# A four-layer graph network on eight cores: one activation for the leaky relu of the heads, and another hand-over from the heads to the output layer

### What does this kernel compute?

```python
def _layernorm(x, axis=-1, eps=1e-05):
    m = jnp.mean(x, axis=axis, keepdims=True)
    v = jnp.var(x, axis=axis, keepdims=True)
    return (x - m) / jnp.sqrt(v + eps)

def _L1_gnn_ref(flow_x, graph, Wh, bh, W_out, b_out):     # 1024 nodes, 64 features, 8 heads of 128
    NEG_INF = -1e+16
    def gat_layer(x, graph, W, b):
        h = x @ W
        s = jnp.einsum('bnd,bmd->bnm', h, h) * graph
        s = jnp.where(s == 0.0, NEG_INF, s)
        a = jax.nn.softmax(s, axis=2)
        return jnp.einsum('bnm,bmd->bnd', a, h) + b
    heads = jax.vmap(lambda W, b: gat_layer(flow_x, graph, W, b))(Wh, bh)
    H, B, N, D = heads.shape
    cat = jnp.moveaxis(heads, 0, 2).reshape(B, N, H * D)
    x = jax.nn.leaky_relu(cat, negative_slope=0.01)
    out = gat_layer(x, graph, W_out, b_out)
    return jax.nn.leaky_relu(out, negative_slope=0.01)

x = _layernorm(x + _L0_gnn_ref(...), axis=-1)
x = _layernorm(x + _L1_gnn_ref(x, adj, ...), axis=-1)
x = _layernorm(x + _L2_gnn_ref(x, adj, ...), axis=-1)
x = _layernorm(x + _L3_gnn_ref(x, adj, ...), axis=-1)
```

### Which lines change?

Leaky relu is one Prelu activation with the bias `k.bh`, in place of a Relu and an Identity with prepared biases; GpSimd copies `cat` where it added two parts. The reciprocals of chunk 14, too, are turned by TensorE and copied by ScalarE and pass through no DMA; chunk 14's product with the head's weights takes `att` in plain fp32. The outputs of chunks 14 and 15 stay in `k.last`, and their product with the output weights is accumulated in PSUM on top of the fold of `k.acc`, in the banks `S_ps[1]`, which heads and output layer now share. The first half of the split into `hi_lo` and `lo_hi` is done in the heads block. `rows_of` in the output layer takes two matmuls for each tile. The two VectorE multiplications that prepared the biases in the first layer are gone.

```diff
-            for c in range(CHUNKS - 1):
+            for c in range(CHUNKS - 2):
                 wait(sp, rb_in, 16 * (c - 1))
                 wait(sp, att_done, c - 1)
                 sp.wait_ge(r_ready, c + 1)
...
-                c = (s - 12) // 4
-                if s % 4 == 0 and 0 <= c < CHUNKS - 1:
+                c = CHUNKS - 1 if s == SLOTS + 6 else (s - 12) // 4
+                if s % 4 == 0 and 0 <= c < CHUNKS - 2:
...
-                c = CHUNKS - 1
                 if s == SLOTS + 2:
 
-                    pe.wait_ge(r_ready, c + 1)
                     pe.wait_ge(s_taken, item(HEADS - 1, NT - 1) + 1)
-                    for q in range(4):
-                        last = pe.transpose(last_row[:, tile(q)], rden[c % 2][:, q:q + 1].broadcast_to([128, 128]), k.ident[:, :])
-                    last.then_inc(row_f, 1)
+                    pe.wait_ge(acc_done, CHUNKS - 3)
+                    pe.matmul(h_ps[:, HALVES[0]], k.two[:, :], k.acc[:, HALVES[0]], start=True, stop=False)
                 if s == SLOTS + 6:
 
-                    pe.wait_ge(pos_done, 1)
-                    t_free(pe, h2_item(c - 1))
-                    pe.matmul(t_bank(h2_item(c - 1))[0:F, :], k.w_out[:, c // 2, :], pos[:, :], start=True, stop=False)
-                    pe.wait_ge(z_done, c)
-                    pe.matmul(t_bank(h2_item(c - 1))[0:F, :], k.w_out[:, c // 2, :], leak[:, :], start=False, stop=True).then_inc(h2_done, 1)
+                    pe.wait_ge(z_done, CHUNKS - 1)
+                    pe.matmul(h_ps[:, HALVES[0]], k.w_out[:, HEADS - 1, :], k.last[0][:, :], start=False, stop=True).then_inc(h_first, 1)
+                if s in (SLOTS + 4, SLOTS + 6):
+
                     pe.wait_ge(att_done, c + 1)
                     t_free(pe, z_item(c))
                     pe.matmul(t_bank(z_item(c))[:, :], k.w_twice[:, c // 2, :], att[:, :], start=True, stop=True).then_inc(z_filled, 1)
+                if s in (SLOTS, SLOTS + 2):
+
+                    n = (s - SLOTS) // 2
+                    c = CHUNKS - 2 + n
+                    pe.wait_ge(r_ready, c + 1)
+                    pe.wait_ge(s_taken, item(HEADS - 1, NT - 2) + 1)
+                    for q in range(4):
+                        last = pe.transpose(last_row[n][:, tile(q)], rden[c % 2][:, q:q + 1].broadcast_to([128, 128]), k.ident[:, :])
+                    last.then_inc(row_f, 1)
...
-            c = CHUNKS - 1
-            pe.wait_ge(pos_done, 2)
-            t_free(pe, h2_item(c))
-            pe.matmul(t_bank(h2_item(c))[0:F, :], k.w_out[:, c // 2, :], last_pos[:, :], start=True, stop=False)
+            pe.wait_ge(acc_done, CHUNKS - 2)
+            pe.matmul(h_ps[:, HALVES[1]], k.two[:, :], k.acc[:, HALVES[1]], start=True, stop=False)
             pe.wait_ge(z_done, CHUNKS)
-            pe.matmul(t_bank(h2_item(c))[0:F, :], k.w_out[:, c // 2, :], last_leak[:, :], start=False, stop=True).then_inc(h2_done, 1)
+            pe.matmul(h_ps[:, HALVES[1]], k.w_out[:, HEADS - 1, :], k.last[1][:, :], start=False, stop=True)
...
-                    act.activation(last_rB[:, :], last_row, ACT.Copy).then_inc(row_wide, 1)
+                if s in (SLOTS, SLOTS + 3):
+                    n = s // (SLOTS + 3)
+                    act.wait_ge(row_f, n + 1)
+                    act.activation(last_rB[n][:, :], last_row[n], ACT.Copy).then_inc(row_wide, 1)
                 c = CHUNKS - 1 if s == SLOTS + 6 else (s - 12) // 4
+                if s == SLOTS + 6:
+                    act.wait_ge(h_first, 1)
+                    act.activation(k.hi_lo[0:64, HALVES[0]], h_ps[:, HALVES[0]], ACT.Copy).then_inc(split_hi, 1)
                 if s == SLOTS + 6 or (s % 4 == 0 and 0 <= c < CHUNKS - 1):
 
                     act.wait_ge(z_filled, c + 1)
-                    to_pos, to_leak = (pos, leak) if c < CHUNKS - 1 else (last_pos, last_leak)
-                    if c < CHUNKS - 1:
-                        wait(act, summed, c)
-                    first = act.activation(to_pos[:, :], t_bank(z_item(c))[:, :], ACT.Relu, bias=k.bias_parts[:, c // 2, 0:1],
-                                           scale=LEAK_UP)
-                    if c >= CHUNKS - 2:
-                        first.then_inc(pos_done, 1)
-                    act.activation(to_leak[:, :], t_bank(z_item(c))[:, :], ACT.Identity, bias=k.bias_parts[:, c // 2, 1:2],
-                                   scale=LEAK).then_inc(z_done, 1)
+                    if c < CHUNKS - 2:
+                        wait(act, cat_done, c)
+                    act.activation((cat if c < CHUNKS - 2 else k.last[c % 2])[:, :], t_bank(z_item(c))[:, :], ACT.Prelu,
+                                   bias=k.bh[:, c // 2:c // 2 + 1], alpha=LEAK).then_inc(z_done, 1)
+                if s == SLOTS + 6:
+                    act.wait_ge(split_hi, 1)
+                    act.activation(k.lo_hi[64:128, HALVES[0]], k.hi_lo[0:64, HALVES[0]].bitcast(F32), ACT.Copy)
...
-            for c in range(CHUNKS - 1):
...
-                if c == CHUNKS - 2:
-                    break
                 pool.wait_ge(z_done, c + 1)
-                wait(pool, cat_done, c)
-                pool.tensor_tensor(cat[:, :], pos[:, :], leak[:, :], ALU.add)
                 wait(pool, h2_done, c - 1)
-                pool.tensor_tensor(cat_hi[c % 2][:, :], pos[:, :], leak[:, :], ALU.add).then_inc(summed, 1)
+                pool.tensor_copy(cat_hi[c % 2][:, :], cat[:, :]).then_inc(summed, 1)
                 pool.wait_ge(summed, c + 1)
                 pool.tensor_tensor(cat_lo[c % 2][:, :], cat[:, :], cat_hi[c % 2][:, :].bitcast(F32), ALU.subtract).then_inc(cat_done, 1)
...
-                    if c == CHUNKS - 1:
-                        dve.wait_ge(row_wide, 1)
-                        dve.tensor_tensor(att[:, :], O_ps[:, :], last_rB[:, :], ALU.mult).then_inc(att_done, 1)
+                    if c >= CHUNKS - 2:
+                        dve.wait_ge(row_wide, c - CHUNKS + 3)
+                        dve.tensor_tensor(att[:, :], O_ps[:, :], last_rB[c % 2][:, :], ALU.mult).then_inc(att_done, 1)
                         return
...
-                if s >= SLOTS + 8:
-                    c = s - SLOTS - 8 + CHUNKS - 2
-                    mine = k.acc[0:F, HALVES[c % 2]]
-                    dve.wait_ge(h2_done, c + 1)
-                    dve.wait_ge(acc_done, c - 1)
-                    dve.tensor_tensor(mine, t_bank(h2_item(c))[0:F, :], mine, ALU.add).then_inc(acc_done, 1)
+                if s == SLOTS + 8:
+                    dve.wait_ge(split_hi, 1)
+                    for out in (k.hi_lo[64:128, HALVES[0]], k.lo_hi[0:64, HALVES[0]]):
+                        dve.tensor_tensor(out, h_ps[:, HALVES[0]], k.hi_lo[0:64, HALVES[0]].bitcast(F32), ALU.subtract)
...
-        hi_lo, lo_hi = sb("hi_lo", [128, N], F32R), sb("lo_hi", [128, N], F32R)
+        hi_lo, lo_hi = k.hi_lo, k.lo_hi
...
-        S_ps = [pb(f"S_ps{i}", [128, N]) for i in range(2)]
...
         h_ps, rows_ps = S_ps[1][0:F, :], T_ps[0][:, :].rearrange("p (t f) -> p t f", t=NT)
...
             def rows_of(tiles):
                 for t in tiles:
-                    last = pe.matmul(rows_ps[:, t, :], k.acc[:, tile(t)], k.two[:, :], start=True, stop=True)
+                    pe.matmul(rows_ps[:, t, :], k.acc[:, tile(t)], k.two[:, :], start=True, stop=False)
+                    last = pe.matmul(rows_ps[:, t, :], k.last[t // 4][:, tile(t % 4)], k.w_out[:, HEADS - 1, :], start=False, stop=True)
                 last.then_inc(rows_f, 1)
 
-            for ch in HALVES:
-                pe.matmul(h_ps[:, ch], k.two[:, :], k.acc[:, ch], start=True, stop=True).then_inc(h_f, 1)
             rows_of(range(4))
             for c, ch in enumerate(HALVES):
 
-                pe.wait_ge(lo_done, c + 1)
-                pe.wait_ge(moved, c + 1)
+                if c == 1:
+                    pe.wait_ge(lo_done, 1)
+                    pe.wait_ge(moved, 1)
                 for n, other in enumerate((hi_lo, lo_hi)):
                     last = pe.matmul(S_ps[0][:, ch], hi_lo[:, tile(0)], other[:, ch], start=(n == 0), stop=(n == 1))
             last.then_inc(s_filled, 1)
...
-            for n, ch in enumerate(HALVES):
-                act.wait_ge(h_f, n + 1)
-                act.activation(hi_lo[0:64, ch], h_ps[:, ch], ACT.Copy).then_inc(hi_done, 1)
-                act.wait_ge(hi_done, n + 1)
-                act.activation(lo_hi[64:128, ch], hi_lo[0:64, ch].bitcast(F32), ACT.Copy).then_inc(moved, 1)
+            ch = HALVES[1]
+            act.activation(hi_lo[0:64, ch], h_ps[:, ch], ACT.Copy).then_inc(hi_done, 1)
+            act.wait_ge(hi_done, 1)
+            act.activation(lo_hi[64:128, ch], hi_lo[0:64, ch].bitcast(F32), ACT.Copy).then_inc(moved, 1)
...
-            for n, ch in enumerate(HALVES):
-                dve.wait_ge(hi_done, n + 1)
-                dve.tensor_tensor(hi_lo[64:128, ch], h_ps[:, ch], hi_lo[0:64, ch].bitcast(F32), ALU.subtract)
```

(60 more changed lines are left out.)

### What does the profiler show before the change?

How to read it: one execution, slowest core, us unless ns; L and a number is a source line. 1 busy time by engine, 2 the same in 40 slices (tenths; PEclk the granted TensorE clock), 3 DMA queues, 4 the chain that set the end, 5 groups by cost and what they waited for, 6 DMA issues and landing times. The chain is left out here.

```text
span 482.5 us, 6345 instructions; the slowest of 8 cores (477.1 to 482.5 us)
## 1 busy us (share of the span) xinstructions
PE 412.9 (86%) x2152; PEld 311.6 (65%) x2154; DVE 372.0 (77%) x593; ACT 327.5 (68%) x514; POOL 247.1 (51%) x197
## 2 busy tenths in 40 slices
PE   4888879999949999999999999999898875893991
PEld 3645658768726787878787878788655664632650
DVE  6676978999867989999898989899647877636113
ACT  4368887996236888889888989889645841863231
POOL 4429978995816044666666565656626004361001
PEclk9997999999957999999999999999999995997896
DMA  6994200000000232111112122211200000000000
GB/s 153 289 171 99 43 2 0 1 0 1 2 0 0 23 23 23 18 21 15 22 16 24 22 24 22 23 22 25 23 1 0 1 0 1 2 0 0 1 0 22
DMA packets 14242, 13.68 MB, mean 28 GB/s; under 512 B 8642, under 2 KB 9858, under 8 KB 14210
## 3 DMA queue, kind: packets, MB, share of 16 engines
q1 hardware_dynamic: 11906, 6.99, 10.7%
q0 software_dynamic: 2304, 6.29, 5.9%
HBM read 15.08 MB, written 0.29 MB: 32 GB/s over the span
## 5 line engine op out<-in xcount | busy, mean ns | idle before, releaser
L1062 DVE TENSOR_TENSOR heads_PTl<-heads_T_ps,heads_PTh 128x512 fp32r<-128x512 f32 x128 | 83.6, 685 | 8.5 <-ACT heads_PTh L955 8.4
L1057 DVE CUSTOM_DVE_ANT_0 heads_neg<-heads_S_ps,program_mask 128x1024 f32<-128x1024 f32 x64 | 77.7, 1216 | 10.7 <-PE heads_S_ps L860 10.1
L964 ACT ACTIVATE heads_P<-heads_neg,heads_nmax 128x1024 f32<-128x1024 f32 x64 | 74.1, 1158 | 14.3 <-DVE heads_nmax L1057 11.8
L955 ACT ACTIVATE heads_PTh<-heads_T_ps 128x512 fp32r<-128x512 f32 x128 | 68.9, 589 | 13.5 <-PE heads_T_ps L872 13.3
L860 PE MATMUL heads_S_ps<-heads_x_cols,heads_y_st 128*128 128x512 f32 x256 | 72.6, 409 | 3.5 <-DVE heads_y_st L1020 2.6
L263 POOL TENSOR_TENSOR first_y<-first_y,first_e 128x1024 f32<-128x1024 f32 x29 | 69.7, 2428 | 6.5 <-ACT first_e L522 5.9
L872 PE MATMUL heads_T_ps<-program_ident,heads_P 128*128 128x128 f32 x512 | 68.4, 274 | 2.1 <-DVE heads_PTl L1062 2.0
L872 PEld LDWEIGHTS heads_T_ps<-program_ident,heads_P 128*128 128x128 f32 x512 | 59.4, 140 | 13.1 <-DVE heads_PTl L1062 5.0
L860 PEld LDWEIGHTS heads_S_ps<-heads_x_cols,heads_y_st 128*128 128x128 f32 x256 | 48.6, 194 | 19.4 <-DVE heads_y_st L1020 5.7
L883 PE MATMUL heads_O_ps<-heads_PTh,heads_x_rows 128*128 128x512 f32 x128 | 56.1, 438 | 1.9 <-DVE heads_att L1031 1.9
L1008 POOL TENSOR_TENSOR heads_cat<-heads_pos,heads_leak 128x512 f32<-128x512 f32 x14 | 18.0, 1288 | 65.6 <-ACT heads_leak L980 65.6
(11 more groups left out here) (359 smaller groups left out, 800.2 us busy)
## 6 DMA issues: line engine op xcount, KB each, us to landing
program_adjT<-in_adjT_dram POOLq DMA_DIRECT2D x8, 512.0 KB, 8.2
heads_rB<-row_dram SPq DMA_DIRECT2D x15, 256.0 KB, 6.1
program_mask<-in_adj_dram POOLq DMA_DIRECT2D x8, 256.0 KB, 17.4
program_wT<-in_WhT_dram SPq DMA_DIRECT2D x2, 256.0 KB
program_w_twice<-in_L_gnn_Wh_dram SPq DMA_DIRECT2D x2, 256.0 KB
program_x<-in_x_dram SPq DMA_DIRECT2D x1, 256.0 KB, 4.0
first_y<-in_HT_dram SPq DMA_DIRECT2D x1, 256.0 KB, 5.1
first_raw_h<-in_H_dram SPq DMA_DIRECT2D x1, 256.0 KB, 5.6
```

The source lines that it names most:

```text
L955: act.activation(PTh[n % 4][:, :], t_bank(t_item(n // 8, n % 8))[:, :], ACT.Copy).then_inc(pt_hi, 1)
L964: act.activation(P[c % 2][:, i % 4, :], neg[i % 2][:, :], ACT.Exp, bias=nmax[:, i % 2, :], scale=-1.0, accum_out=den[c % 2][:, i % 4:i % 4 ...
L1057: dve.tensor_tensor_reduce(neg[i % 2][:, :], S_ps[r % 2][:, :], k.mask[:, i, :], -1.0, 3.0e38, ALU.add, ALU.min, nmax[:, i % 2, :]).then_i ...
L1062: dve.tensor_tensor(PTl[n % 4][:, :], t_bank(t_item(n // 8, n % 8))[:, :], PTh[n % 4][:, :].bitcast(F32), ALU.subtract).then_inc(pt_lo, 1)
```

### How long did it take before?

| | us |
|---|---|
| time, median of 3 runs (lowest to highest) | 482.92 (482.89 to 483.07) |
| the profiled execution's own time | 484.22 |
| its span on the slowest core (477.1 to 482.5 over the cores) | 482.5 |
| PE busy | 412.9 (86%) |
| DVE busy | 372.0 (77%) |
| ACT busy | 327.5 (68%) |
| POOL busy | 247.1 (51%) |

### What was predicted before the run?

It took a chain of small steps at the heads' end as the limit. Gains of 0.5 and 5.1 us less 1.8 for `rows_of` made 3.8 us, hence 479.1 us, with 477.6 to 480.8 in 8 cases of 10.

### Faster or slower?

New time over old: 0.9923, so faster.

The changed kernel takes 479.75 us, the median of 4 runs (479.60 to 479.92); the kernel before took 483.00 us beside it (482.89 to 483.49). The ratio is 0.9923 with a 95% interval of 0.9904 to 0.9942. That is 3.25 us less by the medians. On another chip the two took 479.81 us (6 runs, 478.06 to 480.23) and 483.94 us (11 runs), a ratio of 0.9906 (0.9876 to 0.9936). The prediction was 479.1 us, with a range of 477.6 to 480.8.

The account below looks back on a forecast made before the run.

Parts of the forecast that it names:

- Freed ScalarE in the steady heads: Steady heads: Prelu takes one activation from each chunk, but ScalarE waits for TensorE and VectorE; only 0.5 us gained for all chunks.
- No table switch for Prelu: ScalarE loads one table in the whole program, already running Exp, Tanh and a Prelu; no switch for each chunk expected.
- The pair of matmuls ahead of the last product with the head's weights: End of the heads: this 1.02 us pair leaves the chain; about 0.8 us of it comes after VectorE finished `att`.
- the leak activation: End of the heads: it starts 0.58 us after the other part, some hidden by the matmuls; removing it gains 0.4 us.
- The addition to `k.acc`: End of the heads: this addition leaves the chain, gaining 0.68 us.
- the fold of `k.acc`: End of the heads: fold into `h_ps`, a matmul pair like the 1.02 us one, its first half done earlier; 1.0 us gained.
- the first half of the split: End of the heads: two VectorE operations of 0.68 us leave the chain, gaining 1.36 us.
- The fold's first half goes ahead of time at no cost: End of the heads: the first half of the fold into `h_ps` moves earlier, within the 1.0 us gain; no loss was counted.
- The DMA wait of chunk 14's reciprocals: End of the heads: VectorE's 1.35 us wait gives way to four small transposes and one ScalarE copy; 0.9 us gained.
- `rows_of` doubled: Output layer: start grows from 1.10 to 2.2 us, 0.7 lost; calls between score tiles grow 0.55 each, 1.1 lost.

### Why was the prediction right, and where its sum was not?

The prediction gave 479.1 us, or 3.8 less, and 479.75 us was measured, 3.25 less. The side held, and so did the place and the mechanism of the gain: **it comes from the chain of single steps between the last chunk of the heads and the first scores of the output layer, which fell from 13.50 to 9.09 us as a mean of the cores.** That is more than the whole gain; the rest of the program took 1 us more. Several terms were wrong, one of them in its sign, and that they made up for each other is luck: the total was met better than its parts.

- *Freed ScalarE in the steady heads: 0.5 us gained.* Nothing was gained. With Prelu alone the 64 slots took 191.54 us (191.48 before, 191.59 after the change); ScalarE's idle time ahead of its `PTh` copies grew from 12.1 to 18.3 us, and TensorE's transposes ended it.
- *No table switch for Prelu.* This held. The Trainium skill ("ScalarE activation tables: per-element evaluation and per-set limits", section "What a function is on this engine") says that two functions of one set need no switch and that the same operands cost the same whichever table is read. This case agrees: one table load of 1283 ns in the whole trace, before and after, and the Prelu of 128x512 takes 0.69 us like the Relu before.
- *The pair of matmuls ahead of the last product with the head's weights, and the leak activation: 0.8 and 0.4 us.* The first was right, the second too low. The kernel with Prelu alone has 1.66 us less in the hand-over: 0.82 behind the last product, where 0.4 had been put down, and 0.84 ahead of it. Its end of the heads is shorter too, by 0.5 us on cores without a DMA wait, since the transposed pieces of slot 64 wait for one activation and not two; the prediction had no term for that. It measured 481.48 us for 483.78, so this small part of the change brings 2.3 us.
- *The addition to `k.acc`, the fold of `k.acc` and the first half of the split: 0.68, 1.0 and 1.36 us.* With the split's first half put back into the output layer, the hand-over took 1.2 us more and the kernel 480.87 us, so that term was about right. What the other two bring together is what the runs leave: 4.41 less 1.66 and 1.2, or 1.55 us, for 1.68 put down. No run had them alone.
- *The fold's first half goes ahead of time at no cost.* This is the step that failed most. The fold went into slot 66, behind the last scores of the heads, in TensorE's order ahead of transposes that ScalarE and VectorE were already waiting for. Without it the end of the heads took 13.81 us for 14.96, so it costs 1.15 us there, and the change made that part 0.62 us longer and not 0.9 shorter. Of the kernel's time the runs show 0.4 us of it (479.36 without that fold, on another chip).
- *The DMA wait of chunk 14's reciprocals: 1.35 us, of which 0.9 is gained.* This step failed too. The 1.35 us was the wait of one core; in that run four cores waited 0.3 to 1.5 us and four not at all, 0.5 us as a mean of the eight. The turned row and its copy cost as much on every core: with the DMA put back, the end of the heads was 14.4 to 14.6 us where nothing waited for it, for 14.95. In the same set of runs the kernel took 480.53 us with the DMA and 479.81 without; the intervals overlap, and the traced runs point the other way, so its worth in the kernel's time is not settled.
- *`rows_of` doubled: 0.7 us lost at its start, 1.1 between the score tiles.* At the start 0.2 us was lost: VectorE's wait from the end of the split to its first scores grew from 0.82 to 1.01 us. Between the tiles 0.43 us was lost: VectorE's waits for scores grew from 0.25 to 0.70 us in one slot and from none to 0.58 in the next, and a part came back later, where it no longer waited for ScalarE's copy of the rows and for a `PTh` (0.42 and 0.15 us before).

Together, as means of the cores: 4.41 us gained in the hand-over against 3.5 that the terms gave for it (0.8, 0.4, 0.68, 1.0 and 1.36 less 0.7), 0.62 lost at the end of the heads where 0.9 was to be gained, and 0.43 lost between the tiles for 1.1. The 0.5 us of the steady heads did not come.

### What carries over to other kernels?

When all engines meet at the end of a block, count the single steps between the last piece of one block and the first of the next: there each removed step was worth most of its length (1.2 of 1.4 us for the half split), while 6 us more idle time of an engine that waits for others in the steady part was worth nothing. Work that is moved "ahead of time" is put somewhere in an engine's order; look at who waits for that engine in that slot, for a matmul pair of 1.07 us can cost 1.15 us in a place where TensorE's total busy share still leaves room. A DMA wait seen on one core is the wait of one core (1.35 us there, 0.5 as a mean of the eight): read it on all of them, and price what replaces it, before it goes into a sum.

### What did the runs show of the hardware?

GpSimd's copy with a cast from f32 to fp32r took 0.61 us for 128x512, where its operations on two tensors of that size took 1.27 to 1.29.

```profile
346.09 0.61 POOL L1008 CAST heads_cat_hi<-heads_cat 128x512 fp32r<-128x512 f32 x1 [4.47 <-ACT heads_cat L979]
...
346.79 1.27 POOL L1010 TENSOR_TENSOR heads_cat_lo<-heads_cat,heads_cat_hi 128x512 fp32r<-128x512 f32 x1
```

The granted clock of TensorE falls from 1.00 to 0.50, from 2.4 to 1.2 GHz, between the output layer and the threshold layer, where TensorE has almost nothing to do, and comes back only behind the threshold layer's first work. Cores of one run differ in when. Two cores of the kernel before, 1 and then 4, by windows of 4 us (window, length, busy us of TensorE's matmuls and weight loads, VectorE, ScalarE and GpSimd; the third number from the end is the granted clock):

```profile
398.00:402.00 4.00, 0.00 (x0) 0.00 (x0) 2.22 (x6) 0.42 (x1) 2.23 (x4) 0.65 0.00 0
402.00:406.00 4.00, 2.28 (x11) 2.28 (x12) 2.84 (x5) 0.00 (x0) 3.42 (x7) 0.50 0.01 2
406.00:410.00 4.00, 4.00 (x19) 3.18 (x18) 4.00 (x7) 1.12 (x1) 0.00 (x0) 0.57 0.00 0
```

```profile
394.00:398.00 4.00, 0.00 (x0) 0.00 (x0) 2.30 (x7) 0.42 (x1) 2.15 (x2) 0.50 0.00 0
398.00:402.00 4.00, 2.20 (x11) 2.20 (x12) 2.76 (x5) 0.00 (x0) 3.50 (x7) 0.50 0.01 2
402.00:406.00 4.00, 4.00 (x26) 3.18 (x26) 4.00 (x7) 1.80 (x2) 0.00 (x0) 0.82 0.00 0
406.00:410.00 4.00, 4.00 (x32) 3.10 (x31) 3.90 (x10) 3.20 (x4) 0.00 (x0) 1.00 0.02 4
```

On core 1 TensorE was busy through the whole of 406 to 410 us at a clock of 0.57, and on core 4 the clock was 0.82 in the window in which that work began. The stretch from the output layer's last `PTl` (the last one made from `T_ps`) to the threshold layer's first exponential took 27.8 us on core 1 and 26.8 on core 4, and 26.0 to 27.8 over all cores and kernels. In all 64 of these traces together, eight cores of eight runs, the clock came back 14.2 to 17.6 us behind that `PTl`, and for each us that it came later the stretch was 0.49 us longer (correlation 0.99), which fits a clock of half the speed. This moves single cores by as much as the experiments' smaller effects, and means too: the clock came back after 15.2 and 15.4 us as a mean of the cores in the two traces of the changed kernel, 16.2 without the fold, and 16.6 with Prelu alone and with the split put back. That accounts for the 0.5 us by which this stretch was longer without the fold. Why the moment differs, the traces do not show.
